# Squaring the distance on ScalarE, one pass per head and one maximum per chunk on VectorE

## What was changed

`mix` no longer squares. ScalarE squares each chunk's logarithm in place, after the logarithm and the copy of the next maxima's row, ahead of the exponentials of that position. VectorE multiplies the square with the head's scalar and adds the Euclidean scores from PSUM in one pass per head, and then takes the maxima of all heads of a chunk in one instruction over 1024 columns. The PSUM tile is released after the adding pass, before the maximum.

```diff
@@ produce (TensorE) @@
-                        pe.wait_ge(sc_ok, (at - 1) * NC_ + n + 1)
+                        pe.wait_ge(x_ok, (at - 1) * NC_ + n + 1)
@@ ScalarE @@
+            def square(s, par, c):
+                act.wait_ge(l_ok, s * NC_ + c + 1)
+                nc.scalar.activation(za[:, par, c, :], za[:, par, c, :], ACT.Square).then_inc(sq_ok, 1)
+
...
                         log(s, par, c)
                     if has_prev and c < 5:
                         evac_max(s - 1, c + 1)
+                    if work:
+                        square(s, par, c)
                     if has_prev and c < 5:
                         exps(s - 1, c)
@@ VectorE @@
             def mix(b, par, c, bank2):
 
-                tt = CHUNKS[c][0]
-                dve.wait_ge(l_ok, b * NC_ + c + 1)
+                tt, rows, quads = CHUNKS[c]
+                dve.wait_ge(sq_ok, b * NC_ + c + 1)
                 dve.wait_ge(v_ok, 2 * b + 1)
-                for h, col, width in heads_of(c):
-                    v = za[:, par, c, col:col + width]
-                    last = V.scalar_tensor_tensor(v, v, acb[:, par, tt * H + h:tt * H + h + 1], v, ALU.mult, ALU.mult)
-                last.then_inc(x_ok, 1)
-                dve.wait_ge(x_ok, b * NC_ + c + 1)
+                dve.sem_inc(seen)
                 dve.wait_ge(e_ps, b * NC_ + c + 1)
                 dve.sem_inc(seen)
                 for h, col, width in heads_of(c):
                     v = za[:, par, c, col:col + width]
-                    last = V.tensor_tensor_reduce(out=v, in0=bank2[:, col:col + width], in1=v, scale=1.0,
-                                                  scalar=-3.0e38, op0=ALU.add, op1=ALU.max,
-                                                  accum_out=mxs[:, par, tt * H + h:tt * H + h + 1])
-                last.then_inc(sc_ok, 1)
+                    last = V.scalar_tensor_tensor(v, v, acb[:, par, tt * H + h:tt * H + h + 1],
+                                                  bank2[:, col:col + width], ALU.mult, ALU.add)
+                last.then_inc(x_ok, 1)
+                dve.wait_ge(x_ok, b * NC_ + c + 1)
+                m = mxs[:, par, tt * H:(tt + 1) * H].rearrange("p (g r) -> p r g", r=4)
+                m = m[:, rows[0]:rows[0] + 2, quads[0]:quads[0] + len(quads)]
+                V.tensor_reduce(m, za[:, par, c, :].rearrange("p (r g w) -> p r g w", r=2, g=len(quads)), AX,
+                                ALU.max).then_inc(sc_ok, 1)
```

More of the change, by code:

```diff
@@ L238, in sandwich @@
         l_ok = sem("l_ok")
+        sq_ok = sem("sq_ok")
         x_ok = sem("x_ok")
```

## The program it belongs to

```python
scores_euclid = jnp.einsum('bhtd,bhsd->bhts', q, k) / math.sqrt(D)
...
inner = -jnp.einsum('bhti,bhsi->bhts', q_hyp[..., :1], k_hyp[..., :1]) + jnp.einsum('bhtd,bhsd->bhts', q_hyp[..., 1:], k_hyp[..., 1:])
mdot = jnp.maximum(-inner, 1.0 + 1e-06)
dist = jnp.arccosh(mdot)
scores_hyper = -(dist * dist) / curv_k
scores = (1.0 - alpha) * scores_euclid + alpha * scores_hyper
scores = jnp.where(causal[None, None], scores, -jnp.inf)
attn = jax.nn.softmax(scores, axis=-1) * spike_mask
y = jnp.einsum('bhts,bhsd->bhtd', attn, v)
```

## The kernel as it stood

| what | value |
|---|---|
| median of 3 runs | 1035.87 us |
| profiled execution | 1035.28 us, span 1033.2 us |
| VectorE busy | 851.3 us (82%) |
| TensorE busy | 781.9 us (76%) |
| ScalarE busy | 615.1 us (60%) |
| GpSimd busy | 426.2 us (41%) |
| mean granted TensorE clock | 0.859 of full speed |

### One profiled run, no edit

One profiled execution on the slowest core, in us unless ns is written; L12 is line 12 of the kernel. 1 busy time (PEld: TensorE's weight loads), 2 busy tenths in 40 slices (PEclk: granted clock), 3 DMA queues, 4 the chain that ended last, 5 costly groups with the idle time before them and its releaser, 6 DMA issues.

```text
span 1033.2 us, 20032 instructions
## 1 busy us (share of the span) xinstructions
PE 781.9 (76%) x6080; PEld 548.2 (53%) x6080; DVE 851.3 (82%) x2481; ACT 615.1 (60%) x907; POOL 426.2 (41%) x821
## 2 busy tenths in 40 slices
PE   2640367887697777877868957979949999999993
PEld 1320145665575655655736736758834555555552
DVE  5798999999799799799799889998655777877763
ACT  4441969678668677767776767785432344434323
POOL 2340556856655846747648548524350000000000
PEclk9775569898888988968978879889977999999997
DMA  3040021111311121112111111204200000000000
GB/s 98 0 79 3 0 42 22 31 34 21 43 20 21 22 41 21 22 20 41 21 21 28 34 21 21 41 1 123 68 1 1 1 11 11 11 0 10 11 11 20
DMA packets 76902, 26.98 MB, mean 26 GB/s; under 512 B 67472, under 2 KB 74000, under 8 KB 76832
## 3 DMA queue, kind: packets, MB, share of 16 engines
q1 hardware_dynamic: 76832, 26.22, 12.2%
HBM read 7.34 MB, written 2.10 MB: 9 GB/s over the span
## 4 chain that ended last, share of the span: by engine, by line
PE 44%; DVE 35%; issue 10%; ACT 8%; DVEq 1%; DMA 0%; POOL 0%; ACTq 0%; SPq 0%; POOLq 0%
PE score L886 16%; DVE za L1333 12%; PE yps L690 9%; DVE za L1340 7%; DVE zb L1311 5%; PE tra L668 4%; DVE za L1347 3%; PE yps L905 3%; ACT za L1031 3%; PE tra L664 3%; PE score L591 1%; PE score L611 1%; ACT pt L1004 1%; PE tra L868 1%; ACT L1036 1%
## 5 line engine op out<-in xcount | busy, mean ns | idle before, releaser
L1333 DVE SCALAR_TENSOR_TENSOR za<-za,acb 128x256 f32<-128x256 f32 (+1 forms) x512 | 212.1, 478 | 2.3 <-ACT za L997 2.3
L611 PE MATMUL score<-opd 32*128 32x128 f16 (+1 forms) x1024 | 88.6, 278 | 164.6 <-DVE mxs L1340 96.0
L690 PE MATMUL yps<-pt,vone 128*72 128x128 f32 x1536 | 198.4, 285 | 0.0
L690 PEld LDWEIGHTS yps<-pt,vone 128*72 128x72 f32 x1536 | 180.9, 151 | 6.5 <-issue 3.7
L1340 DVE CUSTOM_DVE_ANT_0 za<-score,za 128x256 f32<-128x256 f32 (+1 forms) x512 | 150.4, 353 | 21.9 <-DVE za L1333 19.5
L886 PE MATMUL score<-big 128*128 128x512 f16 x512 | 154.2, 383 | 0.0
L611 PEld LDWEIGHTS score<-opd 32*128 32x128 f16 x1024 | 32.2, 99 | 220.3 <-DVE mxs L1340 109.5
L1311 DVE TENSOR_SCALAR zb<-score 128x1024 f32<-128x1024 f32 x96 | 113.1, 1217 | 29.7 <-issue 26.0
L668 PE MATMUL tra<-ident,za 128*128 128x128 f32 x768 | 135.9, 307 | 0.0
L512 POOL CAST mterm<-mxs 128x4 bf16<-128x4 f32 (+1 forms) x96 | 48.1, 502 | 194.7 <-DVE mxs L1340 184.4
L1031 ACT ACTIVATE za<-zb 128x1024 f32<-128x1024 f32 x96 | 100.4, 1046 | 40.0 <-DVE zb L1311 39.9
(11 more groups left out here) (184 smaller groups left out, 1243.5 us busy)
## 6 DMA issues: line engine op xcount, KB each, us to landing
big<-in_w SPq DMA_DIRECT2D x1, 2048.0 KB
out_x<-za SPq DMA_DIRECT2D x8, 256.0 KB, 2.3
xin<-in_x SPq DMA_DIRECT2D x1, 512.0 KB, 4.8
opd<-stk SPq DMA_TRANSPOSE x32, 4.3
big<-in_wo SPq DMA_DIRECT2D x1, 256.0 KB
za<-in_w_all SPq DMA_DIRECT2D x1, 200.5 KB, 4.8
za<-in_b_all SPq DMA_DIRECT2D x1, 200.5 KB, 5.4
big<-in_wout SPq DMA_DIRECT2D x1, 64.0 KB
```

The costliest lines, as they stand in the source:

```text
L611: last = nc.tensor.matmul(bank2[:, col:col + width], opd[32 * r:32 * r + 32, par, kind, 0, tt, g, :], opd[32 * r:32 * r + 32, par, kind, 1 ...
L690: last = nc.tensor.matmul(yps[0:YW, col:col + P], vflat[:, par, t, first:first + YW], pt[:, k % 4, n * P:(n + 1) * P], start=(k == 0 and n ...
L1333: last = V.scalar_tensor_tensor(v, v, acb[:, par, tt * H + h:tt * H + h + 1], v, ALU.mult, ALU.mult)
```

## Timing with the edit

The edit cost 3.2% of the run time.

The changed kernel takes 1069.72 us, the median of 4 runs (1068.77 to 1071.35), against 1036.17 us of the kernel before on the same chip: the ratio is 1.0323, with a 95% interval of 1.0293 to 1.0353. The change costs 33.5 us.

A forecast was written before the change was run, and what follows sets the result against it. VectorE was taken to bound the attention steps, with ScalarE taking over after the change. Fifteen steps at about 1.9 us less give 28 us; 1036 minus 28 is 1008 us, 8 times in 10 between 978 and 1034 us.

The forecast's parts named there:

- VectorE bounds the steps, and would be 66 to 103 us less busy: Attention steps: VectorE busy 36.2 us of each 40 us; about 384 us removed, 281 to 318 us added.
- ScalarE would be busy 36 us a step and become the bound: Attention steps: 96 squares at 1.06 us add 6.4 us a step to ScalarE, making it the bound.
- the squares mostly fill the waits of ScalarE for the row of maxima, so that 2 us of hand-offs remain: Ahead of the exponentials: squares fill most of 5.5 us waiting a step; exponentials come somewhat later; 2 us of hand-offs.
- a step would take 38 us: Attention steps: 36 us of ScalarE plus 2 us of hand-offs, about 1.9 us less for each of fifteen steps.
- The way to the other side: Squares on ScalarE's chain delay TensorE and the next maxima: step 41 us, kernel 1050 us; slower by over 0.5%, 0.14.

## Review

### Why the prediction was wrong

The prediction was 1008 us (978 to 1034); the kernel took 1069.72 us.

**The main cause.** ScalarE's square stands between the copied row of maxima and the exponentials, on a round in which TensorE and ScalarE wait for each other. Moving only the square to directly behind its logarithm made the changed kernel 36.4 us faster (1069.72 to 1033.28 us), more than the whole slowdown of 33.5 us. The loss lies in the *log stretch*, the part of a step from the load of the logarithm's table to the load of the roots' table: 28.4 us in place of 23.5 us, while the rest of the step became 2.5 us shorter. Where TensorE's granted clock stayed at 0.97 or more, a log stretch took 22.7 us without ScalarE's squares, 24.2 us with them directly behind the logarithms (seen with the old passes of VectorE) and 26.2 us with them in the change's place. So 3.5 us of the 4.9 us are the squares on the round; the other 1.4 us, an estimate by difference, are slower work of TensorE, whose clock fell in each of the thirteen log stretches read.

**That VectorE bounds the steps, and would be 66 to 103 us less busy:** nearly right. It became 65 us less busy. The adding pass took 174.5 us (forecast 143 to 180) and the maxima 117.3 us (forecast 117). The pass that read both operands from SBUF varied from 333 to 1243 ns in the trace before; the one with an operand in PSUM stays between 339 and 482 ns. The Trainium skill, page "SBUF — State Buffer", section "SBUF: two separate sides", says that a VectorE operation with two SBUF inputs and a GpSimd operation that reads SBUF exclude each other from a shared port pair; this case's trace agrees, as the long ones are gone with the second SBUF operand, and in the kernel before the squaring passes during which GpSimd did nothing took 481 ns at most. With the squares left out altogether the kernel took 998.85 us, so this half of the change is worth about 37 us.

**That ScalarE would be busy 36 us a step and become the bound:** right in the load, and only in part in the bound. It was busy 336.77 us of 400 us, which is 35.4 us of a mean step of 42.1 us, and it does its roots without a wait. In the rest of the step it still waits for TensorE, and TensorE for it.

**That the squares mostly fill the waits of ScalarE for the row of maxima, so that 2 us of hand-offs remain:** this is the step that failed. Between 300 and 700 us these waits were 55.3 us before and are still 38.9 us; the list of waits of the kernel after reads (who waited for whom, total us, times, longest)

```profile
ACT mrow L1015 <- PE yps L651: 38.9, 37, 2.1
ACT ysb L1021 <- PE yps L691: 17.3, 10, 2.7
```

All of ScalarE's idle time is 6.7 us a step (63.2 us of 400 us, times 42.1 us), not 2 us. The wait comes ahead of the copy; the square comes behind it, and holds back the exponentials that TensorE needs before it can turn the next maxima. So more than half of what the squares take up is added to the round. Put ahead of the copy, the square fills the wait: the same waits fell to 15.3 us, and the kernel to 1033.28 us. At the full clock ScalarE idles 6.8 us of a log stretch without squares, 4.1 us with them in the change's place and 2.1 us with them ahead of the copy: 6.4 us of squares filled 2.7 us of waits in the one place and 4.7 us in the other.

**That a step would take 38 us:** it took 42.1 us. Without squares it took 37.4 us, and with the squares directly behind the logarithms 39.6 us. Even in the good place 96 squares cost 34.4 us against none, 2.3 us a step. At the full clock it is 1.5 us (seen with the old passes of VectorE), 1.1 us of it the last square of a step, which stands behind the last copy, where no wait is left to fill; the rest goes with the lower clock. A step of 38 us is what that place would give at the full clock, 24.2 us and 13.6 us of roots, an estimate from these lengths; the prediction put the clock at nothing, without a reason.

**The way to the other side,** squares on the chain from logarithm to exponential, was named, at 1050 us and a small chance. It is what happened, but not through the logarithm: the exponentials of that position belong to the sequence before and need neither the logarithm nor the square; they only stand behind them. It was sized 20 us too low, and TensorE's clock was left out of it. With the change TensorE waits 4.1 to 4.5 us in each step for ScalarE's copy of the first row of maxima (0 to 1.3 us before), and its next four transposes take 1.06 us at 1.2 GHz in all thirteen log stretches read, in place of 0.61 us at 2.4 GHz in most of those before. Over the first 13.4 us behind the load of the logarithm's table the mean granted clock was 1.00 in seven of thirteen steps before and 0.87 in six; with the change it was 0.87 in nine and 0.75 in four. The mean over the whole kernel did not fall (0.859 before, 0.863 with the change); over the log stretches it did, from 0.97 to 0.88, and there the round of TensorE and ScalarE sets the time. With 32 transposes without use put into that wait the changed kernel took 1055.67 us, 14 us less. The Trainium skill, page "TensorE: Matmul & The Clock Gate", section "HAM oscillation — how this bites in real kernels", describes bursts of matmuls that start slow after each wait for their input; this trace agrees, with ScalarE in the part of the DMA.

What stays open: which of the later falls of the clock costs how much, since only the first one of a step was taken away by a run, and why the clock also fell in six of the thirteen log stretches of the kernel before, where TensorE waited 1.3 us at most for that copy. With the squares moved behind the exponentials, also off the round, the kernel took 1052.52 us, not 1033 us. Its one log stretch at the full clock took 24.9 us, and the clock was below full in the other twelve; no run took those falls away.

### What to carry to other kernels

Before work is moved to an engine with idle time, ask where in that engine's order it lands: idle time ahead of an instruction is filled best by work that is issued before that instruction, and behind it the work may lengthen the very round that makes the idle time. The same 96 operations of 1.06 us cost 71 us or 34 us in all by a shift of one place. And count the engine that waits at the other end of the round: here a wait of 4.1 to 4.5 us of TensorE was followed, in every step read, by work at half its clock.

### What the runs showed of the hardware

- 32 transposes without use, 3.66 us per step, made the kernel 14 us faster: a wait of 4.1 to 4.5 us of TensorE was followed by transposes of 1.06 us for four, the filled wait by transposes of 0.61 us.
- The maximum over 1024 columns takes 1221 ns whether it yields 4 or 8 values, and so costs the same as the floor pass over 1024 columns, 1218 ns.
- The squares ran under the table of logarithm and exponential without another load: 1.06 us each, and 96 instructions more in all.
